# The first stage of a gated cross-attention block with routed experts, in another order: context, key-value weight, tanh, roots and value matmuls

## The chip, the cores and the metric

One core of one Trainium2 chip runs the whole kernel as one program. The metric is the device time of one execution in microseconds (us). Before the change it is 165.0 us, the median of three runs (163.84, 165.00 and 166.72).

## What is computed

A block of 16 sequences of 56 tokens (896 tokens, 256 channels) attends to the first 56 context rows of its sequence (the causal mask lets no later one count, so only 56 of 1500 are ever read), and then goes through a mixture of 32 experts with 4 chosen per token. Cut to what matters:

```python
x = x + tanh(g_xattn) * xattn(layernorm(x), ctx)      # Wq 256x256, Wkv 512x64, Wout 256x256, 16 heads of 16
x = x + tanh(g_ffn)   * ffn(layernorm(x))             # 4 of 32 experts (F = 128) and a shared expert (256)

def xattn(q, latent_kv):
    qp = q @ Wq.T
    k, v = split(latent_kv @ Wkv.T)
    scores = where(causal, q_h @ k_h.T / sqrt(16), min)
    return softmax(scores) @ v_h @ Wout.T
```

## The kernel before

It is written by hand as one program for each engine, with semaphores between them; each engine takes its instructions in the order of the code, so the order of the work is the order of the lines.

The sequences are taken in pairs: a tile t (0 to 7) holds two sequences on 2 x 64 partitions, 56 of each 64 in use. The first stage, about the first 32 us, prepares what attention needs: the layernorm of x (`h`), the transposed weights, and keys, queries and values for all tokens. Then a loop over the 8 tiles does scores, softmax, values, out projection and the sum with x, with the routing of the first half of the tokens beside it; then come the shared expert, 16 pairs of experts, and the sum of the parts.

The table `PRE` lists the jobs of the first stage: what TensorE makes, which engine copies it out of PSUM ("act" is ScalarE, "dve" is VectorE), and which PSUM bank holds it. `wkv` and `wq` are transposes of weights, `ctx` the transpose of the context, `k` key matmuls, `v` value matmuls, `h` transposes of four tiles of normalised x in all, `q` query matmuls. TensorE goes through the list up to `LATE`, then does the scores of tile 0, then the rest of the list (`fill_late`). ScalarE and VectorE each copy their own jobs in the order of the list, with other work of theirs in between (`copy_mine`).

The key-value weight comes in twice, side by side in the free dimension (`wkv_sb[:, :, two, :]`), so that one transpose leaves the same weight on both halves of the partitions: the two sequences of a pair are worked on by different halves.

For the layernorm VectorE takes the statistics of half the tiles (L1165, L1168), ScalarE guesses the inverse root as exp(-0.5 ln(var)) (`guess_rstd`, L933 and L935), VectorE corrects the guess in four small steps (`rstd_shift`, L1155 to L1158), and ScalarE applies it (`normalise_half`, L928, one instruction for each tile).
Inputs come over two DMA queues: SyncE's (x in two halves, Wout, gate weight and bias, then zeros and 12 MB of expert weights) and ScalarE's (key-value weight twice, context in two halves, Wq, the two gates, each gate spread over 128 partitions as 4 bytes each). `stay_warm(n, bank)` issues n transposes of the identity whose result nobody reads; GpSimd (`block_diagonal`, L458) spreads the keys of a tile into a block-diagonal form.

## Time and profile before

| | |
|---|---|
| median of three runs | 165.0 us (163.84 to 166.72) |
| time of the profiled execution | 165.21 us, of which its span is 163.7 us |
| mean granted TensorE clock | 0.982 of 2.4 GHz |
| TensorE (PE) busy | 138.7 us, 85% of the span |
| VectorE (DVE) busy | 101.0 us, 62% |
| ScalarE (ACT) busy | 66.0 us, 40% |
| GpSimd (POOL) busy | 57.0 us, 35% |
| chain that ended last | 58% TensorE, 18% VectorE, 10% DMA, 6% ScalarE |

All times in rows are us from the span's start, durations us unless marked ns. PEq, ACTq and SPq are the engines' own issuing of instructions and DMAs. PEld is TensorE's load of the stationary operand. A row of several instructions ("x4") begins with the first one and its duration is their busy time together; rows of one engine can overlap, as an instruction begins before the one ahead of it is drained.

### The profile page before, as it was taken

Reading aid. Unit: us, or ns where it says so; the run is one execution under the profiler, and the core shown is the slowest. Engines: PE = TensorE matmul, PEld = TensorE weight load, DVE = VectorE, ACT = ScalarE, POOL = GpSimd, SP = SyncE. Lnnn points to the kernel's source line nnn. Section 1 sums busy time; section 2 is a strip of 40 time slices with the busy share of each in tenths; the row PEclk is TensorE's granted clock in tenths of the full one; section 3 lists DMA queues with packets and bytes.
Section 4 is the critical chain, followed back from the end, with each engine's and each line's share of the span. In section 5 each row is a group of like instructions: output and inputs, shape, how many; then the busy total and the mean of one; then the engine's idle time right before and its main releaser. Section 6 shows DMA issues by size and latency. Waiting matters only on the chain.

```text
span 163.7 us, 3547 instructions
## 1 busy us (share of the span) xinstructions
PE 138.7 (85%) x1281; PEld 92.1 (56%) x1283; DVE 101.0 (62%) x339; ACT 66.0 (40%) x145; POOL 57.0 (35%) x86
## 2 busy tenths in 40 slices
PE   6839799999999957978889588979999999999740
PEld 6735546566777644854656356744444446768530
DVE  0313959767888856799689998112332245348992
ACT  0415977254554954633546032034444543212100
POOL 7874504422344000025000060777777770000000
PEclk9987999999999999999999999999999999999997
DMA  5999999999999999000007434234332233990006
GB/s 133 202 251 386 383 324 317 311 312 294 307 317 312 309 304 341 22 4 2 0 0 210 140 106 116 66 99 106 105 108 76 83 83 114 415 381 8 0 0 224
DMA packets 35726, 29.77 MB, mean 182 GB/s; under 512 B 4110, under 2 KB 34098, under 8 KB 35710
## 3 DMA queue, kind: packets, MB, share of 16 engines
q1 hardware_dynamic: 31422, 25.38, 52.0%
q0 software_dynamic: 1200, 3.00, 6.8%
q10 hardware_dynamic: 3088, 1.18, 3.6%
q8 instruction: 10, 0.16, 0.4%
q14 instruction: 6, 0.05, 0.1%
HBM read 22.27 MB, written 7.63 MB: 183 GB/s over the span
## 4 chain that ended last, share of the span: by engine, by line
PE 58%; DVE 18%; DMA 10%; ACT 6%; issue 3%; ACTq 1%; SPq 1%; DVEq 0%
PE bank L514 48%; PE bank L517 11%; DMA attn_room<-in_ctx 5%; DMA probs_room<-x_dram 3%; DVE w_sb L1444 3%; DMA x_dram<-x_sb 2%; ACT pT_room L924 2%; DVE w_sb L1445 2%; ACT rows L928 1%; DVE onehot L1418 1%; DVE probs_room L1465 1%; ACT hT L924 1%; DVE ob_lo L1436 1%; DVE st L1165 1%; DVE best L1268 1%
## 5 line engine op out<-in xcount | busy, mean ns | idle before, releaser
L458 POOL TENSOR_TENSOR kroom<-kT,rowmask 128x448 f32<-128x448 f32 x16 | 14.6, 932 | 16.7 <-PE bank L514 14.7
L1423 DVE TENSOR_TENSOR ctxT_room<-ctxT_room,bank 128x128 f32<-128x128 f32 x16 | 4.6, 288 | 24.9 <-ACT ctxT_room L1083 24.9
L483 POOL DMA_INDIRECT slot_room<-token_rows,token x16 | 16.4, 1024 | 9.3 <-DMA token_rows<-rows 4.7
L514 PE MATMUL bank<-w_sb,kroom 128*64 128x256 f32 x128 | 17.3, 391 | 0.7 <-ACT kroom L924 0.4
L924 ACT ACTIVATE pT_room<-bank 128x512 f32<-128x512 f32 x16 | 8.7, 595 | 13.0 <-PE bank L517 12.9
L514 PE MATMUL bank<-ob_hi,onehot 128*128 128x256 f32 x49 | 12.7, 296 | 1.1 <-DVE onehot L1418 1.1
L514 PE MATMUL bank<-hT,kT 128*128 128x448 f32 x32 | 12.9, 546 | 0.0
L514 PE MATMUL bank<-ob_lo,onehot 128*128 128x256 f32 x49 | 12.0, 282 | 0.0
L478 POOL TENSOR_TENSOR kroom<-eoh,entry_split 128x256 bf16<-128x256 bf16 x8 | 5.2, 675 | 18.8 <-DVE eoh L1292 18.8
L514 PEld LDWEIGHTS bank<-ob_hi,onehot 128*128 128x128 f32 x49 | 9.3, 190 | 3.5 <-issue 2.3
L1203 DVE TENSOR_REDUCE rowmax<-bank 128x8 f32<-128x448 f32 x16 | 9.3, 620 | 3.3 <-PE bank L514 3.2
L514 PEld LDWEIGHTS bank<-w_sb,kroom 128*64 128x64 f32 x128 | 7.9, 136 | 5.6 <-issue 3.3
L924 ACT ACTIVATE kroom<-bank 128x256 f32<-128x256 f32 (+1 forms) x18 | 7.2, 402 | 9.6 <-PE bank L517 9.5
L517 PE MATMUL bank<-ident,probs_room 128*128 128x128 f32 x80 | 10.8, 278 | 0.0
L514 PE MATMUL bank<-w_sb,ctxT_room 128*64 128x256 f32 x64 | 10.4, 404 | 0.0
L517 PEld LDWEIGHTS bank<-ident,probs_room 128*128 128x128 f32 x80 | 8.8, 141 | 2.6 <-issue 2.4
L514 PE MATMUL bank<-slot_room,pT_room 128*64 128x34 f32 x256 | 9.0, 225 | 1.4 <-ACT pT_room L924 1.4
L495 POOL DMA_INDIRECT parts<-kT,partrow x9 | 9.1, 1014 | 2.7 <-issue 2.4
L514 PEld LDWEIGHTS bank<-slot_room,pT_room 128*64 128x64 f32 x256 | 8.3, 138 | 3.1 <-issue 3.1
L1083 ACT ACTIVATE ctxT_room<-bank 128x128 f32<-128x128 f32 x16 | 4.4, 277 | 12.8 <-PE bank L514 12.8
L1210 DVE TENSOR_TENSOR probs_room<-bank,rowmax 128x448 f32<-128x448 f32 x16 | 9.2, 619 | 0.3
L514 PE MATMUL bank<-woutT,attn_room 128*128 128x256 f32 x32 | 8.9, 401 | 0.6 <-ACT attn_room L924 0.6
(158 smaller groups left out, 280.0 us busy)
## 6 DMA issues: line engine op xcount, KB each, us to landing
w_sb<-in_L_ffn_w SPq DMA_DIRECT2D x32, 256.0 KB, 5.4
w_sb<-in_L_ffn_w SPq DMA_DIRECT2D x8, 512.0 KB, 6.4
parts<-rows SPq DMA_DIRECT2D x1, 3584.0 KB, 15.8
w_sb<-parts SPq DMA_DIRECT2D x3, 1024.0 KB, 7.0
token_rows<-rows SPq DMA_DIRECT2D x4, 231.0 KB
x_dram<-x_sb SPq DMA_DIRECT2D x4, 224.0 KB
probs_room<-x_dram SPq DMA_DIRECT2D x1, 896.0 KB, 5.0
x_sb<-in_x SPq DMA_DIRECT2D x2, 256.0 KB
```

Source lines behind the costliest of these rows:

```text
L458: pool.tensor_tensor(sbv(kblk[:, t % 2, c, :], "p (b h k) -> p b h k", b=2, h=HPR), src.unsqueeze(2).to_broadcast([P, 2, HPR, S]), rowmask ...
L478: pool.tensor_tensor(EV[n][:, t - t0], EOH[n][:, t - t0].unsqueeze(2).to_broadcast([P, TOPK, 2, E]), entry_split[:, t].unsqueeze(3).to_bro ...
L483: pool.indirect_dma_start(out=gathered[:, i, :], out_offset=None, in_=token_rows, in_offset=bass.IndirectOffsetOnAxis(ap=token[:, i:i + 1] ...
L495: pool.indirect_dma_start(out=parts, out_offset=bass.IndirectOffsetOnAxis(ap=partrow[:, i:i + 1], axis=0), in_=obw[:, i % NOB, :], in_offs ...
L514: return nc.tensor.matmul(out_, lhsT, rhs, start=start, stop=stop, **kw)
L517: return nc.tensor.transpose(out_, in_, ident[0:in_.shape[0], 0:in_.shape[0]])
L924: return nc.scalar.activation(dst, src, ACT.Copy)
L1083: nc.scalar.activation(hid[:, i % 2, :], bank[UP_BANK][:, 0:F], ACT.Silu).then_inc(silu_done, 1)
L1203: ins = nc.vector.tensor_reduce(rowmax[:, c * HPC:(c + 1) * HPC], heads[c], AX.X, ALU.max)
L1210: ins = nc.vector.tensor_tensor(probs[:, t % 2, c * HPC:(c + 1) * HPC, 0:S], heads[c], rowmax[:, c * HPC:(c + 1) * HPC].unsqueeze(2).to_br ...
L1423: nc.vector.tensor_tensor(hid[:, i % 2, :], hid[:, i % 2, :], bank[UP_BANK][:, F:2 * F], ALU.mult).then_inc(hid_ready, 1)
L1444: link(nc.vector.tensor_tensor(p4[:, :, 0:2], p4[:, :, 0:2], p4[:, :, 2:4], ALU.add))
```

## The change

The context's two DMAs are issued ahead of the key-value weight's, the key-value weight is fetched once, and the two gates go ahead of Wq. ScalarE makes the second copy of the key-value weight in SBUF (`wkv_doubled`). On ScalarE the two gates' tanh, with its table load, is now ahead of all other work; the load for ln and exp follows it, and the other two loads are gone. In `PRE` the context is first, the key-value weight is copied by VectorE, the `h` jobs stand ahead of the first `v` jobs, and `LATE` now begins at `("v", 1, 0)`, so the second pair of value matmuls goes behind the scores of tile 0. The first half's normalisation is ahead of ScalarE's key copies, the second half's guess is ahead of its copy of Wq, and VectorE finishes the second half's roots ahead of the copies of `h`. The warming transposes are 28, 4 and 6 in place of 24, 12, 5 and 6.

```diff
@@ -267,7 +267,7 @@
         HALF = NTOK // 2
         ADD_AT = [NPAIR, NPAIR + 1, NPAIR + 2, NPAIR + 2]
-        NWARM = 24
+        NWARM = 28
         NWAIT = 8
         NIDENT, NEPS = 2, 3
         NCONST = 25
@@ -277,14 +277,14 @@
         PARTS = [(0, 2), (2, 4), (4, 6), (6, NC)]
-        PRE = [(("wkv",), "act", 0), (("ctx",), "act", 1), (("k", 0, 0), "act", 2), (("k", 0, 1), "act", 3),
-               (("k", 1, 0), "dve", 4), (("k", 1, 1), "dve", 5), (("wq",), "act", 6), (("v", 0, 0), "act", 7),
-               (("v", 0, 1), "act", 0), (("h", 0), "dve", 1), (("h", 1), "dve", 4), (("q", 0, 0), "dve", 5),
+        PRE = [(("ctx",), "act", 1), (("wkv",), "dve", 0), (("k", 0, 0), "act", 2), (("k", 0, 1), "act", 3),
+               (("k", 1, 0), "dve", 4), (("k", 1, 1), "dve", 5), (("wq",), "act", 6), (("h", 0), "dve", 1),
+               (("h", 1), "dve", 4), (("v", 0, 0), "act", 7), (("v", 0, 1), "act", 0), (("q", 0, 0), "dve", 5),
                (("q", 0, 1), "dve", 6), (("v", 1, 0), "dve", 2), (("v", 1, 1), "act", 3), (("h", 2), "act", 4),
                (("h", 3), "act", 5), (("wout",), "dve", 6), (("gate",), "act", 7), (("q", 1, 0), "dve", 4),
                (("q", 1, 1), "dve", 5)]
         JOBS = [job for job, _, _ in PRE]
-        LATE = JOBS.index(("h", 2))
+        LATE = JOBS.index(("v", 1, 0))
         LAST = len(PRE) - 1
         def wait_pre(eng, n):
@@ -522,7 +522,7 @@
                 dst = bank[PRE[n][2]]
                 kind = job[0]
                 if kind == "wkv":
-                    pe.wait_ge(wkv_in, 32)
+                    pe.wait_ge(wkv_doubled, 1)
                     for c in range(4):
                         last = tr(dst[:, c * P:(c + 1) * P], wkv_sb[:, c].rearrange("p two l -> p (two l)"))
                 elif kind == "ctx":
@@ -583,14 +583,11 @@
             pe.wait_ge(consts, NIDENT)
             stay_warm(NWARM, 7)
             for n, (job, _, _) in enumerate(PRE[:LATE]):
-                if job == ("ctx",):
-                    stay_warm(12, 7)
+                if job == ("wkv",):
+                    stay_warm(4, 7)
                 if job == ("k", 0, 0):
                     pe.wait_ge(zero_tile, 2)
-                    stay_warm(5, 7)
-                if job == ("h", 0):
-                    wait_job(pe, "ctx")
-                    stay_warm(6, 1)
+                    stay_warm(6, 7)
                 if job[0] != "v":
                     fill_pre(n, job)
                 elif job[2] == 0:
@@ -599,7 +596,11 @@
             def fill_late(first, last):
                 for n in range(first, last + 1):
-                    fill_pre(n, JOBS[n])
+                    job = JOBS[n]
+                    if job[0] != "v":
+                        fill_pre(n, job)
+                    elif job[2] == 0:
+                        fill_values(n, job[1])
             def scores(t):
@@ -911,14 +912,13 @@
         @block.scalar
         def _(act):
-            for two in range(2):
-                act.dma_start(wkv_sb[:, :, two, :], wkv.rearrange("(c p) l -> p c l", p=P)).then_inc(wkv_in, 16)
             ctx_v = ctx.rearrange("(t two) s c -> two s t c", two=2)
             for two in range(2):
                 act.dma_start(ctx_sb[two * BP:(two + 1) * BP, :, :], ctx_v[two, 0:BP]).then_inc(ctx_in, 16)
-            act.dma_start(wq_sb, wq.rearrange("(c p) n -> p c n", p=P)).then_inc(wq_in, 16)
+            act.dma_start(wkv_sb[:, :, 0, :], wkv.rearrange("(c p) l -> p c l", p=P)).then_inc(wkv_in, 16)
             act.dma_start(g_sb[:, 0:1], g_xattn.partition_broadcast(P)).then_inc(g_in, 16)
             act.dma_start(g_sb[:, 1:2], g_ffn.partition_broadcast(P)).then_inc(g_in, 16)
+            act.dma_start(wq_sb, wq.rearrange("(c p) n -> p c n", p=P)).then_inc(wq_in, 16)
             def copy(dst, src):
                 return nc.scalar.activation(dst, src, ACT.Copy)
@@ -934,7 +934,12 @@
                 act.wait_ge(log_ready, n + 1)
                 nc.scalar.activation(rstd[:, t0:t1], rstd[:, t0:t1], ACT.Exp, scale=-0.5).then_inc(guess_ready, 1)
+            nc.scalar.preload_act_table_set("exp_and_others")
+            act.wait_ge(g_in, 32)
+            nc.scalar.activation(tg_sb[:, :], g_sb[:, :], ACT.Tanh).then_inc(gates_done, 1)
             nc.scalar.preload_act_table_set("natural_log_exp_and_others")
+            act.wait_ge(wkv_in, 16)
+            copy(wkv_sb[:, :, 1, :], wkv_sb[:, :, 0, :]).then_inc(wkv_doubled, 1)
             def normalise_half(half):
                 act.wait_ge(stats1_ready, half + 1)
@@ -953,16 +958,12 @@
             copy_mine(0, JOBS.index(("ctx",)))
             act.wait_ge(consts, NEPS)
             guess_rstd(0, 0, NT // 2, 1)
+            normalise_half(0)
             copy_mine(JOBS.index(("k", 0, 0)), JOBS.index(("k", 0, 1)))
-            normalise_half(0)
-            copy_mine(JOBS.index(("wq",)), JOBS.index(("wq",)))
             guess_rstd(1, NT // 2, NT, 2)
-            copy_mine(JOBS.index(("v", 0, 0)), JOBS.index(("v", 0, 1)))
+            copy_mine(JOBS.index(("wq",)), JOBS.index(("v", 0, 1)))
             normalise_half(1)
             copy_mine(JOBS.index(("v", 1, 1)), JOBS.index(("h", 3)))
-            nc.scalar.preload_act_table_set("exp_and_others")
-            act.wait_ge(g_in, 32)
-            nc.scalar.activation(tg_sb[:, :], g_sb[:, :], ACT.Tanh).then_inc(gates_done, 1)
             def normalise_x1(n):
@@ -1028,8 +1029,6 @@
                     exp_scores(i)
                 if i == 0:
                     copy_mine(JOBS.index(("gate",)), LAST)
-                if i == ROUTED[0][1] + 1:
-                    nc.scalar.preload_act_table_set("natural_log_exp_and_others")
                 if first:
                     for later in range(2, MAXR):
                         copy_h2T(0, later)
@@ -1179,14 +1178,14 @@
                         copy_pre(n, PRE[n][0], nc.vector.tensor_copy).then_inc(pre_dve, 1)
             half_statistics(0)
-            finish(rstd_shift(0, NT // 2, stats1_ready))
-            copy_mine(0, JOBS.index(("k", 1, 1)))
+            first = rstd_shift(0, NT // 2, stats1_ready)
+            next(first, None)
+            copy_mine(JOBS.index(("wkv",)), JOBS.index(("wkv",)))
+            finish(first)
             half_statistics(1)
-            second = rstd_shift(NT // 2, NT, stats1_ready)
-            next(second, None)
-            copy_mine(JOBS.index(("h", 0)), JOBS.index(("h", 1)))
-            finish(second)
-            copy_mine(JOBS.index(("q", 0, 0)), JOBS.index(("v", 1, 1)))
+            copy_mine(JOBS.index(("k", 1, 0)), JOBS.index(("k", 1, 1)))
+            finish(rstd_shift(NT // 2, NT, stats1_ready))
+            copy_mine(JOBS.index(("h", 0)), JOBS.index(("q", 0, 1)))
             def turn(routing):
```

Three places show how the instructions move. The first is the head of ScalarE's program, before the change: `kroom` holds the key-value weight (its natural and its transposed form), `attn_room` the context as it comes in, `pT_room` Wq, `ctxT_room` the transposed context, `rstd` the roots, `probs_room` the normalised x.

```order
L915 DMA kroom<-in_L_xattn_Wkv_expand 128x4x64 x2
L918 DMA attn_room<-in_ctx 64x8x64 x2
L919 DMA pT_room<-in_L_xattn_Wq 128x2x256
L920 DMA g_sb<-in_g_xattn 128x1
L921 DMA g_sb<-in_g_ffn 128x1
L937 ACT_TABLE_LOAD
L924 ACTIVATE kroom<-bank 128x512 [waits pre_filled]
L924 ACTIVATE ctxT_room<-bank 128x448 [waits pre_filled]
L933 ACTIVATE rstd<-mv,eps_col 128x4 [waits variance_ready,consts]
L935 ACTIVATE rstd<-rstd 128x4 [waits log_ready]
```

The same place after the change:

```order
L917 DMA attn_room<-in_ctx 64x8x64 x2
L918 DMA kroom<-in_L_xattn_Wkv_expand 128x4x64
L919 DMA g_sb<-in_g_xattn 128x1
L920 DMA g_sb<-in_g_ffn 128x1
L921 DMA pT_room<-in_L_xattn_Wq 128x2x256
L937 ACT_TABLE_LOAD
L939 ACTIVATE tg_sb<-g_sb 128x2 [waits g_in]
L940 ACT_TABLE_LOAD
L924 ACTIVATE kroom<-kroom 128x4x64 [waits wkv_in]
L924 ACTIVATE ctxT_room<-bank 128x448 [waits pre_filled]
L933 ACTIVATE rstd<-mv,eps_col 128x4 [waits variance_ready,consts]
L935 ACTIVATE rstd<-rstd 128x4 [waits log_ready]
```

The wait for the gates (`g_in`) now stands ahead of every copy of ScalarE, with a second table load and the copy of the weight between it and the context's copy.

The second place is TensorE between the transposes of Wq and the scores of tile 0, as a difference: `pT_room` is Wq, `probs_room` the `h` jobs, `kroom,ctxT_room` a `v` pair, `hT,kroom` a `q` pair, `causal` and `kroom,qT` the scores.

```order
 L517 MATMUL bank<-ident,pT_room 128x128 x4
+L517 MATMUL bank<-ident,probs_room 128x128 x8
 L514 MATMUL bank<-kroom,ctxT_room 64x128 x16
-L517 MATMUL bank<-ident 128x128 x6
-L517 MATMUL bank<-ident,probs_room 128x128 x8
 L514 MATMUL bank<-hT,kroom 128x448 x4
+L514 MATMUL bank<-causal,ident_bf 128x448 x2
+L514 MATMUL bank<-kroom,qT 64x224 x8
 L514 MATMUL bank<-kroom,ctxT_room 64x128 x16
-L514 MATMUL bank<-causal,ident_bf 128x448 x2
-L514 MATMUL bank<-kroom,qT 64x224 x8
```

The `h` transposes go ahead of the first `v` pair, and the scores of tile 0 ahead of the second.

The third place is VectorE around the key copies (`kT`) and the copies of `h` (`hT`), before the change:

```order
L315 COPY kT<-bank 128x4x112 [waits pre_filled] x2
L1165 BN_STATS st<-x_sb 128x6 [waits x_in1]
L1165 BN_STATS st<-x_sb 128x6 x3
L1168 BN_AGGR mv<-st 128x2 [waits dve_chain]
L1168 BN_AGGR mv<-st 128x2 x3
L1151 TENSOR_SCALAR rs_a<-mv 128x4 [waits variance_ready]
L327 COPY hT<-bank 128x2x224 [waits pre_filled] x2
L1155 SCALAR_TENSOR_TENSOR rs_b<-rstd 128x4 [waits guess_ready,dve_chain]
L1156 TENSOR_TENSOR rs_b<-rs_b,rs_a 128x4 [waits dve_chain]
L1157 SCALAR_TENSOR_TENSOR rstd<-rs_b,rstd 128x4 [waits dve_chain]
L1158 SCALAR_TENSOR_TENSOR shift<-mv,rstd 128x4 [waits dve_chain]
```

And after it, from the key copies on:

```order
L315 COPY kT<-bank 128x4x112 [waits pre_filled,variance_ready]
L315 COPY kT<-bank 128x4x112 [waits pre_filled]
L1150 TENSOR_SCALAR rs_a<-mv 128x4
L1154 SCALAR_TENSOR_TENSOR rs_b<-rstd 128x4 [waits guess_ready,dve_chain]
L1155 TENSOR_TENSOR rs_b<-rs_b,rs_a 128x4 [waits dve_chain]
L1156 SCALAR_TENSOR_TENSOR rstd<-rs_b,rstd 128x4 [waits dve_chain]
L1157 SCALAR_TENSOR_TENSOR shift<-mv,rstd 128x4 [waits dve_chain]
L327 COPY hT<-bank 128x2x224 [waits pre_filled] x2
```

The statistics of the second half went ahead of the key copies, and the four root steps now stand ahead of the copies of `h`.

## Rows read from the trace of the kernel before

**Rows 1.** The page's first line: the span.
```profile
span 163.7 us, 3547 instructions
```
**Rows 2.** Chain that ended last, in order of time: start, duration, what.
```profile
2.57 8.22 DMA attn_room<-in_ctx
...
19.69 4.28 PE bank L514 x40
23.99 1.46 PE bank L514 x18
25.45 1.70 PE bank L517 x14
```
**Rows 3.** Timeline, ScalarE's DMA issues: start, duration, line, what.
```profile
1.84 1.38 ACTq L918 DMA_DIRECT2D attn_room<-in_ctx  x2
3.25 0.88 ACTq L919 DMA_DIRECT2D pT_room<-in_L_xattn_Wq  x1
...
4.68 0.50 ACTq L921 DMA_DIRECT2D g_sb<-in_g_ffn  x1
```
**Rows 4.** Tile attn_room: its transfers' time from issue to landing.
```profile
DMA to landing us min/median/max: 6.7/7.5/8.2
```
**Rows 5.** DMA issues of the first 16 us: KB each, median us to landing.
```profile
pT_room<-in_L_xattn_Wq ACTq DMA_DIRECT2D x1, 256.0 KB, 8.6
...
g_sb<-in_g_ffn ACTq DMA_DIRECT2D x1, 0.5 KB, 8.3
```
**Rows 6.** Timeline, ScalarE's work: start, duration, line, what, idle before.
```profile
14.56 0.98 ACT L924 ACTIVATE kT<-bank 128x448 f32<-128x448 f32 x2 [1.89 <-PE bank L514]
15.43 2.07 ACT L928 ACTIVATE probs_room<-x_sb,shift,rstd 128x256 f32<-128x256 f32 x4
...
24.07 1.21 ACT L924 ACTIVATE slot_room<-bank 64x512 f32<-64x512 f32 x2 [0.78 <-PE bank L514]
...
27.07 1.28 ACT L963 ACT_TABLE_LOAD   x1
28.37 0.20 ACT L965 ACTIVATE tg_sb<-g_sb 128x2 f32<-128x2 f32 x1
```
**Rows 7.** Timeline, TensorE: warming transposes, keys, the second value pair.
```profile
6.03 1.47 PE L517 MATMUL bank<-ident 128*128 128x128 f32 x12
...
11.46 1.27 PE L517 MATMUL bank<-ident 128*128 128x128 f32 x5
12.67 2.71 PE L514 MATMUL bank<-ctxT_room,kroom 64*128 64x448 f32 x8
...
22.87 1.10 PE L514 MATMUL bank<-kroom,ctxT_room 64*64 64x128 f32 x32
```
**Rows 8.** Windows: stretch, us, busy (instructions) PE, PEld, DVE, ACT, POOL; PEclk; DMA; GB/s.
```profile
11.50:14.50 3.00, 3.00 (x12) 1.85 (x12) 0.64 (x4) 0.93 (x3) 1.28 (x7) 0.50 1.11 374
```
**Rows 9.** Timeline, VectorE: a root step, copies of h, q and Wout.
```profile
13.38 0.16 DVE L1158 SCALAR_TENSOR_TENSOR shift<-mv,rstd 128x4 f32<-128x4 f32 x1
...
18.40 1.15 DVE L327 COPY hT<-bank 128x448 f32<-128x448 f32 x2
...
19.46 0.39 DVE L1155 SCALAR_TENSOR_TENSOR rs_b<-rstd 128x4 f32<-128x4 f32 x1
19.88 0.86 DVE L1156 TENSOR_TENSOR rs_b<-rs_b,rs_a 128x4 f32<-128x4 f32 x1
...
22.98 0.62 DVE L318 COPY qT<-bank 128x448 f32<-128x448 f32 x1 [0.88 <-PE bank L514]
...
27.97 0.68 DVE L322 COPY woutT<-bank 128x512 f32<-128x512 f32 x1
```
**Rows 10.** Timeline, GpSimd: the block-diagonal keys of one tile.
```profile
18.90 1.82 POOL L458 TENSOR_TENSOR kroom<-kT,rowmask 128x448 f32<-128x448 f32 x2
```
**Rows 11.** Timeline, the tile loop: ScalarE's third load and the statistic behind it.
```profile
53.88 1.28 ACT L1032 ACT_TABLE_LOAD   x1
...
55.05 0.18 DVE L1247 BATCH_NORM_AGGREGATE mv<-st 128x2 f32<-128x6 f32 x1
```

2 lines of the change are left out of this document (1 added, 1 removed).

## The prediction

> **What bounds the kernel now.** I read the chain of work that ended last first, then the timeline of each engine over the first 40 us, then the landing of the DMAs behind it, and last the tile loop, to see which of its waits would take up a shift.
>
> The page's first line gives a span of 163.7 us [rows 1]; the execution took 165.21 us, so 1.5 us lie outside the span and stay as they are. The median of the runs shown is 165.0, and I carry differences over to that. The chain begins with the context's transfer, from 2.57 to 10.79 [rows 2]. TensorE has by then done all it could: twelve warming transposes from 6.03 end at 7.50 [rows 7], and it stands until the context has landed. From then on TensorE carries the chain, first at the lower of its two clock levels: granted 0.50, 1.2 GHz, from 11.5 to 14.5 [rows 8], after that idle stretch. The query matmuls start at 19.69, the scores of tile 0 at 23.99, and from 25.45 transposes follow up to 27.15, when the second half's query matmuls begin [rows 2]. In the tile loop TensorE is the engine that the others wait for, so what the first stage gains or loses up to the start of that loop I take to pass to the end unchanged.
>
> **The change, part by part.** *The gates.* ScalarE's issues show two context transfers, the first starting at 1.84 [rows 3]; they land 6.7 and 8.2 us after issue [rows 4], so at 8.5 and 10.8. They are the third and fourth transfer of their queue, 128 KB each. Now the context is first and second, and the key-value weight is third. The gates are the fourth and fifth, and their tanh stands at the head of ScalarE's program. ScalarE's whole first stage now waits for them. Before, Wq, issued at 3.25, landed after 8.6 us, at 11.85, and the second gate, issued at 4.68, after 8.3, at 12.98 [rows 3, 5], so two gates behind a transfer cost 1.13 us. Third place then 1.13 more gives 8.5 + 1.1 = 9.7 as one bound; the landing of the old fourth place, a far larger transfer than a gate, gives 10.8 as the other. I take the middle, 10.2.
>
> *From the gates to the keys.* Tanh 0.20 and a table load 1.28 [rows 6]. The load ahead of the tanh lies in the wait and costs nothing. The copy of the weight, 256 elements a partition, has no row: it lies between the tanh's 0.20 for two elements and the 0.49 of one key copy of 448 (0.98 for two) [rows 6]; I take 0.40, nearer the latter. With 0.1 for the hand-overs it ends at 12.2. A row of ScalarE's own bears on the load: the old one runs from 27.07 to 28.35 and the tanh begins at 28.37, with nothing between [rows 6].
>
> The Trainium skill, "ScalarE: Activation LUTs", section "What ACT_TABLE_LOAD costs", puts a switch of set at about 2.66 us, the load's 1283 ns and a drain of some 1380; by that the sum would be 1.4 higher, and the trace agrees only with the load.
>
> TensorE then stands still from about 7.5 to 12.2, longer than before, so I expect the lower clock again. Four transposes of the weight at 0.25 each (five took 1.27 [rows 7]) end at 13.2. VectorE's copy of 512 columns takes 0.68 [rows 9], to 13.9. Six warming transposes take 1.5, to 14.7, and stand ahead of the keys in TensorE's order. So the keys start at 14.7, where they started at 12.67 [rows 7], 2.0 later. At the full clock a warming transpose takes 0.12 (twelve took 1.47 [rows 7]): the keys would start at 13.4. The early context buys nothing, as its copy is behind all this on ScalarE.
>
> *From the keys to the queries.* VectorE corrects the first roots after its copy of the weight, at 13.9: four steps of 0.16 and their hand-overs [rows 9], 0.75, to 14.65. ScalarE normalises four tiles in 2.07, to 16.75, and copies two keys in 0.98, to 17.7 [rows 6]; two small instructions for the second guess, about the tanh's 0.20 each, and hand-overs bring it to 18.3. The keys end at 14.7 + 2.7 = 17.4, and VectorE's last key copy, also about 0.6, at 18.0, in time for that. Then come the second half's four root steps, now ahead of the copies of `h`. Undisturbed they end at 19.05. In the trace two of the four took 0.39 and 0.86 in place of 0.16 [rows 9], and the second ended as GpSimd's spreading of keys, 1.82 us from 18.90, did [rows 10]. In the new order that spreading starts at about 17.3, when the first key of each kind is copied, and runs to 19.2, over the root steps: I add 0.7 (0 and 0.9, the excess of the two, are the bounds). The copies of `h`, 1.15 [rows 9], end at 20.95, and the queries start at 21.05 in place of 19.69 [rows 2]: 1.35 later, bounds 0.65 and 1.55 for one landing of the gates. Moving the `h` transposes ahead of the values and taking six warming transposes out spares TensorE time, but VectorE's copies of `h` set this point.
>
> *The scores.* Before, the second value pair followed the queries, 22.87 to 23.97 [rows 7], over the last query copy, 22.98 to 23.60 [rows 9]. The scores can now start at that copy's end, 23.65 where it was 23.99: 0.35 gained.
>
> *The values behind the scores.* Their 1.10 is now in front of the second half's query matmuls. More: those need ScalarE's copies of `h` 2 and 3, which now come behind its copies of the value pair, 1.21 [rows 6]. From the end of the scores: 1.10 + 1.21 + 0.98 (two copies of 448 columns, as for the keys) + 0.1 = 3.4. Before it was 27.15 - 25.45 = 1.70 [rows 2]. So 1.7 is lost if ScalarE is late as reckoned, 1.10 if TensorE alone decides; I take 1.6, as TensorE's other transposes there fill no more than part of it.
>
> *The loads taken away.* The one at 27.07 and its tanh delayed only the softmax of tile 0, whose transposes TensorE reached well after. The one in the loop ends at 55.16, and the statistic that the next instruction waits for at 55.23 [rows 11]. Both were hidden; worth 0, at most 0.1. The 128 KB less of weight counts only through the places in the queue above.
>
> **Sum.** 1.35 - 0.35 + 1.6 = 2.6 us longer: 167.8 for the profiled execution's kind, and 167.6 against the median of 165.0, 1.6% slower. The gates' bounds add -0.5 or +0.6.
>
> **Rivals.**
>
> *The gates land in time (not slower).* They are 4 bytes a partition, and could slip in beside the weight, at 8.5 or before. Each us earlier gives one back, and if TensorE then keeps the full clock, the keys gain 1.3 more. Landing at 8.5 with the full clock: -1.7 and -1.3 from the sum, 164.6. It turns at a landing of about 8.7 with the full clock, or 7.6 without. For it: in the trace the second gate lands only 1.13 behind Wq. Against: the third place of the queue itself took to 8.5. A gain over 2% would need the gates near 5.5, where only the first two transfers can be.
>
> *One transfer's time later (slower by over 2%).* The gates fall behind a further transfer of the other queue; the fourth place's 10.8 and 1.1 more is 11.9, 1.7 above my value: 169.3. For it: each further transfer of ScalarE's queue landed later than the one ahead. Against: the gates are the smallest transfers there, and the fourth place is the slowest that a row shows.
>
> *A switch of table costs more than its load (slower by over 2%).* The load for ln and exp now stands between tanh and weight copy, where every engine waits. If ScalarE had to empty itself for it, at the price of one more load, the sum is 2.6 + 1.3, 168.9. Against: the 0.02 between load and tanh in the row above. The Trainium skill, "ScalarE: Activation LUTs", same section, is the rule for it.
>
> *The stage's slack takes it up (no change).* If GpSimd's work stays clear of the root steps, the low clock does not come and ScalarE's value copies hide behind the transposes: 2.6 - 0.7 - 0.6 - 1.3 = 0.0, 165.0.
>
> **Chances.** My forecast, gates between 9.7 and 10.8 and most of the terms: 0.52. Gates in time: 0.14. A transfer later: 0.18. Costlier switch: 0.04. Slack: 0.12. The range that leaves out no more than 2 in 10 goes from 165.0, the slack case, to 169.4, just over the late one; the likeliest alone is 166.3 to 168.7. Slower by over 2% means above 168.3, about what a measurement of this kernel can tell from no change: the two late cases, 0.22, and the upper part of my own, 0.08: 0.30. Faster by over 2%, below 161.7, needs what no row supports: 0.04. The rest, 0.66, is within 2%.
>
> **What would show it.** Right: after the change ScalarE's first work is a tanh at about 10.2, released by the gates, and the weight's copy ends at 12.2; the context's transposes are done by 7.5, yet its copy comes after 12; TensorE's clock is 0.50 when the keys start at about 14.7; queries at 21, with root steps of more than 0.16 just ahead; the scores of tile 0 at 25, and a wait for ScalarE's `h` copies ahead of the second half's queries at about 29.8. Wrong: a tanh before 8.7, or keys before 13, or queries before 19.7; then the first stage is shorter and the sum changes sign. If the tile loop starts late by these 2.6 us but the end does not, the loop had slack that I did not see.

## The result, and the profile after

The changed kernel takes 173.57 us (median, 171.58 to 174.72), the kernel before 165.02 in the same comparison: a ratio of 1.049, with an interval of 1.043 to 1.055. The ratio leaves out executions more than 1.5% above the fastest of their kernel, while the medians hold them all. The change makes the kernel about 5% slower. The prediction said 167.6 and a range up to 169.4; it named the right side and most of the places, but four of its terms on the way to the queries were too small, a gain that it counted on did not come, and none of its rivals reached this time.

| | before | after |
|---|---|---|
| profiled execution, its span | 165.21, 163.7 us | 171.9, 170.4 us |
| mean granted TensorE clock | 0.982 | 0.968 |
| TensorE / VectorE / ScalarE / GpSimd busy, us | 138.7 / 101.0 / 66.0 / 57.0 | 139.6 / 102.2 / 64.5 / 57.2 |

The busy times hardly moved: the 6.7 us of span are waits. The profiled execution is 1.7 us under the median; a second profile of the same kernel (further down, "The changed kernel again") shows another execution.

From the page of the changed kernel, the span and the clock in 40 slices:

```profile
span 170.4 us, 3529 instructions
...
PEclk9995799999999999999999999999999999999995
```

The chain that ended last, in order of time (start, duration, what), answers to [rows 2]:

```profile
3.73 7.88 DMA g_sb<-in_g_ffn
...
11.86 1.28 ACT L940
...
13.15 0.42 ACT kroom L924
...
13.62 2.39 PE bank L517 x10
16.01 3.34 PE bank L514 x8
...
20.56 0.66 DVE rs_a L1150
...
21.24 0.86 DVE rs_b L1154
...
22.13 0.87 DVE rs_b L1155
...
23.38 1.08 DVE hT L327 x2
...
24.59 3.26 PE bank L514 x8
27.85 0.02 issue
27.87 0.64 DVE qT L318
28.51 0.35 issue
28.86 2.40 PE bank L514 x50
...
31.28 0.60 ACT slot_room L924
...
32.52 0.99 ACT hT L924 x2
...
33.64 4.74 PE bank L514 x26
```

Before the change TensorE carried the chain from 10.83 to 15.43 and again from 19.69 on. Between the two stood VectorE, with both key copies behind the keys' end, the second half's statistics and the copies of `h`; the opening of the prediction took this part for TensorE's as well:

```profile
12.74 2.69 PE bank L514 x8
15.43 1.14 DVE kT L315 x2
16.56 1.32 DVE st L1165 x4
...
18.49 0.42 DVE hT L327
```

The chain now goes from the second gate's transfer over ScalarE, TensorE, VectorE, TensorE and ScalarE: each engine waits for the one ahead. The second half's queries start at 33.64 where they started at 27.20, 6.44 later, and the span is 6.7 longer: as predicted, what the first stage lost passed to the end.

ScalarE's timeline (start, duration, line, what, in brackets the idle time before) shows the wait for the gates at the head, and the second table load with nothing behind it, as in [rows 6]:

```profile
11.64 0.20 ACT L939 ACTIVATE tg_sb<-g_sb 128x2 f32<-128x2 f32 x1 [5.64 <-DMA g_sb<-in_g_ffn]
11.86 1.28 ACT L940 ACT_TABLE_LOAD   x1
13.15 0.42 ACT L924 ACTIVATE kroom<-kroom 128x256 f32<-128x256 f32 x1
```

TensorE's timeline: context transposed early, then idle until the weight's copy, and idle again ahead of the queries [rows 7]:

```profile
7.88 0.66 PE L517 MATMUL bank<-ident,attn_room 128*128 128x128 f32 x4 [1.00 <-DMA attn_room<-in_ctx]
...
13.62 1.11 PE L517 MATMUL bank<-ident,kroom 128*128 128x128 f32 x4 [4.65 <-ACT kroom L924]
...
15.94 3.36 PE L514 MATMUL bank<-ctxT_room,kroom 64*128 64x448 f32 x8
...
24.59 3.25 PE L514 MATMUL bank<-hT,kroom 128*128 128x448 f32 x8 [2.73 <-DVE hT L327]
```

The windows (columns as in [rows 8]) give the lower clock level, 0.50, for the whole stretch around the keys; the idle 4.65 us precede it:

```profile
14.50:19.00 4.50, 4.50 (x16) 2.30 (x14) 2.94 (x13) 2.84 (x7) 0.19 (x1) 0.50 1.09 387
```

VectorE's second root steps [rows 9]:

```profile
20.48 0.73 DVE L1150 TENSOR_SCALAR rs_a<-mv 128x4 f32<-128x4 f32 x1
21.24 0.85 DVE L1154 SCALAR_TENSOR_TENSOR rs_b<-rstd 128x4 f32<-128x4 f32 x1
22.13 0.86 DVE L1155 TENSOR_TENSOR rs_b<-rs_b,rs_a 128x4 f32<-128x4 f32 x1
23.02 0.16 DVE L1156 SCALAR_TENSOR_TENSOR rstd<-rs_b,rstd 128x4 f32<-128x4 f32 x1
```

And GpSimd's spreading of keys beside them [rows 10]:

```profile
20.11 0.93 POOL L458 TENSOR_TENSOR kroom<-kT,rowmask 128x448 f32<-128x448 f32 x1 [0.36 <-DVE kT L315]
20.98 0.20 POOL L467 MEMSET probs_room<- 128x128 f32 x1
21.14 1.82 POOL L458 TENSOR_TENSOR kroom<-kT,rowmask 128x448 f32<-128x448 f32 x2
```

GpSimd's memset ends at 21.18, its next two pieces of spreading (0.91 each) at 22.05 and 22.96; the three long root steps end at 21.21, 22.09 and 22.99, each 0.03 to 0.04 behind one of these.

### The profile page after: what moved, and what is told of

The parts are those of the page before. It is cut to its first block, busy times and chain, and to the rows that moved or that the text cites. A ratio compares the mean times of both kernels' runs of the same rounds, so it can differ in the third digit from the quotient of the medians.

```text
span 170.4 us, 3529 instructions
## 1 busy us (share of the span) xinstructions
PE 139.6 (82%) x1272; PEld 92.5 (54%) x1274; DVE 102.2 (60%) x340; ACT 64.5 (38%) x144; POOL 57.2 (34%) x86
## 4 chain that ended last, share of the span: by engine, by line
PE 57%; DVE 23%; ACT 8%; DMA 5%; issue 3%; ACTq 2%; DVEq 0%
PE bank L514 47%; PE bank L517 10%; DMA g_sb<-in_g_ffn 5%; DVE w_sb L1443 2%; ACT hT L924 2%; ACT pT_room L924 2%; DVE w_sb L1444 1%; DVE best L1267 1%; DVE qT L1370 1%; ACT rows L928 1%; DVE score L1261 1%; DVE onehot L1417 1%; ACTq L917 1%; DVE probs_room L1464 1%; DVE ob_lo L1435 1%
## 5 line engine op out<-in xcount | busy, mean ns | idle before, releaser
L517 PE MATMUL bank<-ident,probs_room 128*128 128x128 f32 x80 | 10.8, 278 | 0.0
L924 ACT ACTIVATE kroom<-bank 128x256 f32<-128x256 f32 (+1 forms) x17 | 6.6, 391 | 9.9 <-PE bank L517 9.8
L514 PE MATMUL bank<-hT,kroom 128*128 128x448 f32 x16 | 6.8, 555 | 3.5 <-DVE hT L327 2.7
```

The lines of the kernel that those rows point to most:

```text
L514: return nc.tensor.matmul(out_, lhsT, rhs, start=start, stop=stop, **kw)
L517: return nc.tensor.transpose(out_, in_, ident[0:in_.shape[0], 0:in_.shape[0]])
L924: return nc.scalar.activation(dst, src, ACT.Copy)
```

## The experiments

Each part was put back, or one suspected cost taken away. Times are medians; "2nd queries" is the start of the second half's query matmuls in the profile, 27.20 before the change and 33.64 after. The ratio is to the kernel before in the same comparison: 165.0 us for the first row, 165.4 for the next four, 164.9 for the four behind them, then 164.3 and 165.0 for two each. Gains in the medians are against the changed kernel's 173.57. In the four runs from "tanh late" to "values ahead" the gates landed at 9.9 to 10.8 in place of 11.61, so their medians hold an earlier landing besides the part that was put back; what a part is worth is read from the stretch behind the landing.

| run | us | ratio, interval | queries from, length | 2nd queries |
|---|---|---|---|---|
| changed | 173.57 | 1.049 (1.043 to 1.055) | 24.59, 3.25 | 33.64 |
| tanh late | 169.42 | 1.023 (1.007 to 1.038) | 20.57, 4.64 | 31.01 |
| kept busy | 173.35 | 1.054 (1.041 to 1.067) | 22.39, 4.94 | 33.13 |
| h first | 169.42 | 1.030 (1.019 to 1.041) | 20.53, 3.25 | 29.57 |
| values ahead | 169.95 | 1.027 (1.012 to 1.042) | 22.16, 4.94 | 31.34 |
| before, context's DMA first | 170.12 | 1.027 (1.013 to 1.042) | 23.16, 3.25 | 30.64 |
| before, weight once | 162.17 | 0.985 (0.977 to 0.993) | 16.39, 3.25 | 23.87 |
| the same, reordered | 163.66 | 0.993 (0.988 to 0.998) | 16.52, 3.25 | 24.00 |
| changed again | 173.18 | 1.055 (1.045 to 1.065) | 23.57, 4.94 | 34.48 |
| GpSimd held | 169.88 | 1.035 (1.028 to 1.042) | 22.58, 3.25 | 31.62 |
| three parts undone | 164.48 | 0.998 (0.993 to 1.002) | 18.15, 3.25 | 25.62 |
| gates' DMAs first | 169.61 | 1.029 (1.015 to 1.042) | 20.42, 4.94 | 31.16 |
| weight's DMA first | 172.35 | 1.047 (1.036 to 1.057) | 23.71, 4.94 | 34.62 |

**Tanh late.** The changed kernel with tanh and table loads where they were.

```diff
-            nc.scalar.preload_act_table_set("exp_and_others")
-            act.wait_ge(g_in, 32)
-            nc.scalar.activation(tg_sb[:, :], g_sb[:, :], ACT.Tanh).then_inc(gates_done, 1)
             nc.scalar.preload_act_table_set("natural_log_exp_and_others")
...
             copy_mine(JOBS.index(("v", 1, 1)), JOBS.index(("h", 3)))
+            nc.scalar.preload_act_table_set("exp_and_others")
+            act.wait_ge(g_in, 32)
+            nc.scalar.activation(tg_sb[:, :], g_sb[:, :], ACT.Tanh).then_inc(gates_done, 1)
...
+                if i == ROUTED[0][1] + 1:
+                    nc.scalar.preload_act_table_set("natural_log_exp_and_others")
```

> The changed kernel, with the tanh and the three table loads back in their old places; all else of the change stays. Theory A (the gates): ScalarE's wait for the gates, until 11.64, and the load behind it, 1.28, hold the weight's copy, which began at 13.15. The weight itself, issued at 2.51, landed 8.5 us later, at 11.0, so its copy should now begin at 11.05, and the keys about 2.1 earlier than 15.94, at 13.8; the queries follow by about 2, and the time falls from 173.6 to about 171.4. Rival (the place in the DMA queue): the weight's landing at 11.0 is itself what is late, and most of the loss stays: not more than 2.1 of some 8 us come back. Rival (the clock alone): keys start earlier but run as slowly, and the queries gain under 1.

Measured: 169.42, 4.2 less, more than expected. The weight's copy began at 9.49, as the weight landed, 3.66 earlier than in the changed kernel:

```profile
9.49 0.42 ACT L924 ACTIVATE kroom<-kroom 128x256 f32<-128x256 f32 x1 [3.69 <-DMA kroom<-in_L_xattn_Wkv_expand]
```

About 1.6 of the 3.66 is an earlier landing of the weight itself (9.4 in place of 11.0). The wait for the gates with the table load behind it costs the rest, 2.1 us, in the changed kernel's trace, and would cost 2.9 in this one, where the gates landed at 10.8. The keys began at 12.65, as early as before the change. The queries then came at 20.57, for the most part at the lower clock (4.64), after TensorE had stood 3.37 us. So the wait is not all of the loss: with the keys back in time the kernel is still 2.3% slower than before.

**Kept busy.** 36 warming transposes in place of 4 between context and weight.

```diff
-                    stay_warm(4, 7)
+                    stay_warm(36, 7)
```

> The changed kernel, with 36 warming transposes in place of 4 between the context's and the weight's transposes, so that TensorE, which stood from 8.97 to 13.62, has work up to about 12.9. Theory B (the clock): the weight's transposes (1.11), the six warming ones (1.49) and the keys (3.36) ran at half the clock; at the full one they take about 0.6, 0.8 and 1.7. The keys then start about 1.0 earlier, at 14.9, and end at 16.6 in place of 19.3; the queries start 1.5 to 2.5 earlier than 24.59 and the time falls to about 171.5. Rival (ScalarE's and VectorE's steps set the queries whatever the keys cost): the keys end 2.5 earlier, the queries under 1 earlier, time above 172.7.

Measured: 173.35, no gain. The keys ran at the full level, 1.84 us in place of 3.36, and ended 3.34 earlier, at 15.96 (0.95 of it is the gates' earlier landing). The queries began only 2.20 earlier, at 22.39, as four of VectorE's root steps took 0.80 to 0.85 here, and after 3.53 idle us they took 4.94. What the clock gave back at the keys went to VectorE's steps and to the clock at the queries.

**h first.** VectorE copies `h` ahead of the second root steps, as before the change.

```diff
-            finish(rstd_shift(NT // 2, NT, stats1_ready))
-            copy_mine(JOBS.index(("h", 0)), JOBS.index(("q", 0, 1)))
+            second = rstd_shift(NT // 2, NT, stats1_ready)
+            next(second, None)
+            copy_mine(JOBS.index(("h", 0)), JOBS.index(("h", 1)))
+            finish(second)
+            copy_mine(JOBS.index(("q", 0, 0)), JOBS.index(("q", 0, 1)))
```

> The changed kernel, with VectorE's copies of h ahead of the second half's root steps again, as before the change. Theory C: the root steps, of which three took 0.73, 0.85 and 0.86 beside GpSimd's spreading of keys, delay the copies of h, which the queries wait for: the copies begin at about 21.3 in place of 23.30, the queries 2.0 to 2.4 earlier, time about 171.4. Rival: the copies of h meet the same slowdown or wait for the transposes, and the queries gain under 0.5.

Measured: 169.42. From the end of the weight's copy to the queries it is 8.65 us (11.88 to 20.53), where it was 11.02 (13.57 to 24.59): 2.37 less. The rest of what this profile gained is an earlier landing of the gates, the tanh at 9.95.

**Values ahead.** The second value pair ahead of the scores again.

```diff
-        LATE = JOBS.index(("v", 1, 0))
+        LATE = JOBS.index(("h", 2))
...
-            copy_mine(JOBS.index(("h", 0)), JOBS.index(("q", 0, 1)))
+            copy_mine(JOBS.index(("h", 0)), JOBS.index(("v", 1, 1)))
```

> The changed kernel, with the second value pair ahead of the scores of tile 0 again (LATE back to the job h 2, VectorE's copy of that pair back behind the queries). From the start of the scores to the second half's queries it took 4.78 us, against 3.21 before the change. Theory D: the values behind the scores cost that 1.57, less 0 to 0.35 that the earlier scores gain: time 172.0 to 172.4. Rival: ScalarE's and VectorE's later copies take up the difference and nothing comes back.

Measured: 169.95. From the scores' start to the 2nd queries it is 3.21 us (28.13 to 31.34) in place of 4.78: 1.57, the predicted 1.6. The whole difference is 3.6 in the median; in this profile the gates landed 1.5 us earlier as well (tanh at 10.13), so the 1.57 of the stretch is the figure to keep.

**Before, with the context's DMA first.** The kernel before, its two context DMAs issued ahead of the two of the weight, nothing else.

```diff
-            for two in range(2):
-                act.dma_start(wkv_sb[:, :, two, :], wkv.rearrange("(c p) l -> p c l", p=P)).then_inc(wkv_in, 16)
             ctx_v = ctx.rearrange("(t two) s c -> two s t c", two=2)
...
+            for two in range(2):
+                act.dma_start(wkv_sb[:, :, two, :], wkv.rearrange("(c p) l -> p c l", p=P)).then_inc(wkv_in, 16)
```

> The kernel before, with only the order of ScalarE's DMAs changed: the context's two ahead of the key-value weight's two; TensorE still takes the weight first. Theory E (the place in the queue): after the change the context landed by 7.9 and the weight, third, at 11.0, no earlier than the fourth transfer before (10.8), as the queue's first packets are seen about 1 us later. Here the weight's second transfer, fourth again, lands at 11.5 to 12.5; its transposes, ScalarE's copy and the keys follow, the keys at 13.5 to 14.5 in place of 12.67, time 166 to 168. Rival (the order of the same four transfers costs nothing): the fourth lands at 10.8, keys within 0.5 of 12.67, time 165.

Measured: 170.12, 2.7% slower than the kernel before, and 2 us more than expected. TensorE's order still begins with the weight, and its transposes waited for the weight until 11.55:

```profile
11.55 1.11 PE L517 MATMUL bank<-ident,kroom 128*128 128x128 f32 x4 [4.60 <-DMA kroom<-in_L_xattn_Wkv_expand]
```

The twelve warming transposes behind them then took 2.77 us at the lower clock, and the keys began at 17.07. The 2nd queries come 3.44 us later than before the change. The rest of this profile's 4.8 lies behind the first stage, where the granted clock was 0.68 from 65 to 70 us.

**Before, with the weight once.** The kernel before, the weight still first but fetched once; VectorE copies the second half at the head of its program.

```diff
...
-            for two in range(2):
-                act.dma_start(wkv_sb[:, :, two, :], wkv.rearrange("(c p) l -> p c l", p=P)).then_inc(wkv_in, 16)
+            act.dma_start(wkv_sb[:, :, 0, :], wkv.rearrange("(c p) l -> p c l", p=P)).then_inc(wkv_in, 16)
...
-                    pe.wait_ge(wkv_in, 32)
+                    pe.wait_ge(wkv_doubled, 1)
...
+            dve.wait_ge(wkv_in, 16)
+            nc.vector.tensor_copy(wkv_sb[:, :, 1, :], wkv_sb[:, :, 0, :]).then_inc(wkv_doubled, 1)
```

> The kernel before, with one edit: the key-value weight is fetched once, still first of ScalarE's queue, and VectorE, idle there, copies it to the other half. Theory E: the context becomes second and third and lands where the third did, at 8.5; TensorE stands only 1 us, the clock stays full, the keys start at 9.5 to 10.5 in place of 12.67 and take under 2.0; the time falls by 2 to 4, to 161 to 163. Rival (one transfer fewer frees nothing, as after the change): the context lands at about 10.5, time 165.

Measured: 162.17, faster than both kernels, 1.5% under the kernel before (0.7 to 2.3%). The weight lands 2.4 us after issue, the copy is done before the context has landed, and one transfer less stands ahead of the context. TensorE stands 0.52 us ahead of the context's transposes in place of 3.33, and the keys run at the full level (1.87 in place of 2.71): keys at 9.63, 3.0 earlier than before. VectorE's and TensorE's rows:

```profile
3.24 2.38 DVE L1181 COPY kroom<-kroom 128x256 f32<-128x256 f32 x1 [3.24 <-DMA kroom<-in_L_xattn_Wkv_expand]
```

```profile
8.25 0.66 PE L517 MATMUL bank<-ident,attn_room 128*128 128x128 f32 x4 [0.52 <-DMA attn_room<-in_ctx]
...
9.63 1.87 PE L514 MATMUL bank<-ctxT_room,kroom 64*128 64x448 f32 x8 [0.18 <-ACT ctxT_room L923]
```

**The same, reordered.** The run before, with the order changes that could still be thought useful.

```diff
-               (("k", 1, 0), "dve", 4), (("k", 1, 1), "dve", 5), (("wq",), "act", 6), (("v", 0, 0), "act", 7),
-               (("v", 0, 1), "act", 0), (("h", 0), "dve", 1), (("h", 1), "dve", 4), (("q", 0, 0), "dve", 5),
+               (("k", 1, 0), "dve", 4), (("k", 1, 1), "dve", 5), (("wq",), "act", 6), (("h", 0), "dve", 1),
+               (("h", 1), "dve", 4), (("v", 0, 0), "act", 7), (("v", 0, 1), "act", 0), (("q", 0, 0), "dve", 5),
...
-                if job == ("h", 0):
-                    wait_job(pe, "ctx")
-                    stay_warm(6, 1)
...
+            normalise_half(0)
             copy_mine(JOBS.index(("k", 0, 0)), JOBS.index(("k", 0, 1)))
-            normalise_half(0)
...
+            half_statistics(1)
             copy_mine(0, JOBS.index(("k", 1, 1)))
-            half_statistics(1)
```

> The kernel of the run before this one, with three orders of the change added: ScalarE normalises the first half ahead of its key copies, the jobs h stand ahead of the first value pair (and six warming transposes are gone), VectorE takes the second half's statistics ahead of its key copies; its root steps stay behind the copies of h, the second value pair ahead of the scores, the tanh where it was. Theory: these orders save time once the gates and the root steps are not in the way: queries 1 to 2 earlier than in that run, time 160 to 162. Rival: VectorE's copies of h set the queries either way, under 0.5 between the two.

Measured: 163.66, beside 162.17 for the run without them: no gain. From the keys' start to the queries it is 6.43 us (10.09 to 16.52) in place of 6.76 (9.63 to 16.39), within what the rival said: the `h` transposes came earlier on TensorE and there waited 0.82 us for VectorE's copy of the keys. That this run is slower does not come from its first stage: the two profiles differ by 0.13 at the 2nd queries and by 2.0 in the span, and from 60 to 65 us the granted clock was 0.81 here and 1.00 in the run without.

**The changed kernel again**, unedited, for a second profile.

> The changed kernel once more, unedited, for its scatter: gates were seen landing at 9.95 to 11.64 in kernels with the same DMAs. [...] Another profile shows another landing, and the stretch from the weight's copy to the queries within 1 of 11.0. Rival: landing and stretch repeat, and the spread lies behind the first stage.

Measured: 173.18. The landing hardly moved, with the tanh at 11.41 in place of 11.64, and from the end of the weight's copy to the queries it is 10.22 us in place of 11.02. The queries took 4.94 us:

```profile
23.57 4.94 PE L514 MATMUL bank<-hT,kroom 128*128 128x448 f32 x8 [2.88 <-DVE hT L327]
```

```profile
23.50:28.50 5.00, 4.93 (x8) 2.17 (x8) 0.62 (x1) 1.77 (x4) 0.00 (x0) 0.66 1.13 308
```

The mean granted clock of that stretch is 0.66, against 1.00 in the first profile of the same kernel. The keys, in turn, took 2.47 in place of 3.36. So of the 1.69 us that the queries took longer 0.84 is left at the 2nd queries, and 0.9 in the span (171.3). Nothing was edited: the low stretches of the clock move from one execution to the next. Of the sixteen executions of this kernel on record, the five with a mean granted clock of 0.968 or 0.969 took 171.6 to 172.6, the eleven with a lower one 172.0 to 174.7. Where in them the low stretch lay is known for the two profiles alone.

**GpSimd held.** The changed kernel, with GpSimd's spreading of keys behind VectorE's copies of `h`.

```diff
+            wait_job(pool, "h", 1)
             for t in range(NT):
                 block_diagonal(t)
```

> The changed kernel, with one edit: GpSimd spreads no keys before VectorE's copies of h are out. In the changed kernel VectorE's second root steps took 0.73, 0.85, 0.86, 0.16 us (20.48 to 23.18), and each of the three long ones ended as a spreading of GpSimd's did. My theory: GpSimd's work beside them is what lengthens them. Then the four steps take 0.16 each and about 0.7 together, the copies of h and the query matmuls come about 1.9 us earlier after the end of the weight's copy, and the time is about 171.6 (170.5 to 172.5). Rival: VectorE's steps are long by themselves or by the hand-overs; then they stay at 0.7 to 0.9 and the time stays at 173.5. Second rival: the gain is given back, as GpSimd's spreading ends later and the scores of tile 0 wait for it: the steps are short and the time stays at 173.5.

Measured: 169.88, 3.7 less, and more than expected. The profiles have 2.0 of it (a span of 168.4 in place of 170.4), both with the full clock at the queries (3.25 us, here after 0.83 idle in place of 2.73). All four executions lie within 0.5 us. The other 1.7 has the size by which the changed kernel's median lies above its first profile; that it is the lower clock at the queries, spared here by the shorter stand, is likely, but not shown. The root steps are all short now:

```profile
20.43 0.16 DVE L1151 TENSOR_SCALAR rs_a<-mv 128x4 f32<-128x4 f32 x1
20.62 0.16 DVE L1155 SCALAR_TENSOR_TENSOR rs_b<-rstd 128x4 f32<-128x4 f32 x1
20.82 0.16 DVE L1156 TENSOR_TENSOR rs_b<-rs_b,rs_a 128x4 f32<-128x4 f32 x1
```

The weight's copy began at 13.14, as in the changed kernel, and the queries at 22.58, 2.01 earlier. The scores of tile 0 did not wait for the later spreading. So GpSimd's work beside them is what lengthened the steps.

The Trainium skill, "SBUF — State Buffer", section "SBUF: two separate sides", says that GpSimd shares a pair of SBUF ports with VectorE's operations in two-port modes or, where GpSimd's instruction reads SBUF, with two SBUF inputs, that whichever comes first holds it for its whole instruction, and that the other blocks. The trace agrees for the two steps with two inputs: 0.85 and 0.86 beside the spreading, 0.16 without it. The step of 0.73 has one input and ended behind GpSimd's memset; in which mode it ran no run here shows.

VectorE's copies out of PSUM kept their length beside the spreading: the two copies of `h` took 1.14 from 16.86 on in "three parts undone", where GpSimd worked from 15.99 to 19.73.

**Three parts undone.** The changed kernel with the edits of "tanh late", "h first" and "values ahead" together.

```diff
-        LATE = JOBS.index(("v", 1, 0))
+        LATE = JOBS.index(("h", 2))
...
-            finish(rstd_shift(NT // 2, NT, stats1_ready))
-            copy_mine(JOBS.index(("h", 0)), JOBS.index(("q", 0, 1)))
+            second = rstd_shift(NT // 2, NT, stats1_ready)
+            next(second, None)
+            copy_mine(JOBS.index(("h", 0)), JOBS.index(("h", 1)))
+            finish(second)
+            copy_mine(JOBS.index(("q", 0, 0)), JOBS.index(("v", 1, 1)))
```

> The changed kernel with three of its parts put back together: tanh and its table loads behind the first stage, the copies of h ahead of the second roots, the second value pair ahead of the scores. What stays of the change: the context ahead of the weight in the queue, the weight fetched once and copied by ScalarE. One at a time the three gave back 4.1, 4.1 and 3.6 us of 173.6. If they add up, the time is about 161.8. My theory: they don't, as part of each was another clock level or another landing of the gates; from the stretches of the traces (weight's copy ends at 9.9 as with the late tanh, then 8.65 to the queries, 3.25 or 4.94 for them, 4.3 to the second half's queries) that point comes at 26.1 to 27.8, where it is 27.2 before the change, so 164 to 165.8. Rival: the context ahead of the weight costs by itself what it cost in the kernel before, 5 us; then 168 to 170.

Measured: 164.48, a ratio of 0.998 (0.993 to 1.002): the three together are the whole loss. Alone they gave 4.2, 4.2 and 3.6, 11.9 in all, together 9.1. The three single runs also had the gates 0.8 to 1.7 earlier than the changed kernel; here they landed at 11.6 again, and nothing waited for them. How much of the overlap is this and how much the clock no run separates. What stays of the change here (the context first, the weight fetched once as third transfer and copied by ScalarE, the new orders of `h`, of the first normalisation and of the second statistics) is worth nothing either way. The weight once and first, copied by VectorE, is worth 1.5%.

**Gates' DMAs first.** The changed kernel, the gates' two DMAs ahead of the context's.

```diff
+            act.dma_start(g_sb[:, 0:1], g_xattn.partition_broadcast(P)).then_inc(g_in, 16)
+            act.dma_start(g_sb[:, 1:2], g_ffn.partition_broadcast(P)).then_inc(g_in, 16)
             ctx_v = ctx.rearrange("(t two) s c -> two s t c", two=2)
...
-            act.dma_start(g_sb[:, 0:1], g_xattn.partition_broadcast(P)).then_inc(g_in, 16)
-            act.dma_start(g_sb[:, 1:2], g_ffn.partition_broadcast(P)).then_inc(g_in, 16)
```

> The changed kernel with the two gates' DMAs issued ahead of the context's and the weight's; all else as it is. In the changed kernel the gates, fourth and fifth, landed at 11.6 and held ScalarE's whole program. My theory: it is their place in the queue that makes them late, not their 128 pieces of 4 bytes. Then they land by about 4, the tanh stands right behind its table load at about 6, and the weight's copy waits for the weight alone, which is now last of the three: 10 to 11.5 in place of 13.15, so the time falls by 1.7 to 3.2, to 170.4 to 171.9. Rival: such small pieces land late in any place (after 8); then the tanh comes at 9 or later, the copy at 11 or later, and the time is 172 or more.

Measured: 169.61, 4.0 less, 0.8 under the expected stretch. ScalarE's rows:

```profile
5.65 0.20 ACT L939 ACTIVATE tg_sb<-g_sb 128x2 f32<-128x2 f32 x1
...
10.23 0.42 ACT L924 ACTIVATE kroom<-kroom 128x256 f32<-128x256 f32 x1 [3.08 <-DMA kroom<-in_L_xattn_Wkv_expand]
```

The gates landed 3.0 and 4.3 us after issue, in place of 7.2 and 7.9, and the tanh waited for nothing. So their place made them late, not their small pieces; the weight, now last of the three, lands at 10.2 and sets the keys. The keys ran at the full clock (1.84), the queries again did not (4.94).

The Trainium skill, "DMA: Bandwidth & Descriptors", section "Queues, rings and completion order", says that each DMA engine takes the descriptors of one queue in the order of that queue. The trace agrees: the same two transfers took 3.0 and 4.3 us at the head and 7.2 and 7.9 behind three others.

**Weight's DMA first.** The changed kernel, its one weight DMA ahead of the context's.

```diff
+            act.dma_start(wkv_sb[:, :, 0, :], wkv.rearrange("(c p) l -> p c l", p=P)).then_inc(wkv_in, 16)
             ctx_v = ctx.rearrange("(t two) s c -> two s t c", two=2)
...
-            act.dma_start(wkv_sb[:, :, 0, :], wkv.rearrange("(c p) l -> p c l", p=P)).then_inc(wkv_in, 16)
```

> The changed kernel with the one weight DMA issued ahead of the context's; the gates stay fourth and fifth, all else as it is. With the kernel before and one weight the weight landed at 3.2 and the context at 8.2. My theory: the weight lands at about 3.3 and the context near 8.2 again, but ScalarE stands at the gates' wait until about 11, so the weight's copy starts at 12.3 to 13.2 and the time stays at 172.5 to 173.7: an early weight is worth nothing behind the tanh. Rival: the place of the weight behind the context is itself what costs; then the keys start 3 us or more earlier and the time is below 170.5.

Measured: 172.35 (171.21 to 172.86), just under the expected stretch: little or no gain. The weight landed 2.6 us after issue, and lay there until the tanh:

```profile
11.17 0.20 ACT L939 ACTIVATE tg_sb<-g_sb 128x2 f32<-128x2 f32 x1 [5.35 <-DMA g_sb<-in_g_ffn]
```

Behind a wait at the head of ScalarE's program an early weight is worth little or nothing.

## Why the prediction was wrong, point by point

- **The gates' landing: the step that failed first.** Predicted 10.2, bounds 9.7 to 10.8, from two landings of the old queue. Measured 11.61 (3.73 + 7.88). In five more profiles with the same list of transfers the tanh stood at 9.95, 10.13, 10.69, 11.41 and 11.62. Three of the six lie above the bounds, both profiles of the unedited kernel among them: the bounds took two landings of one trace for the spread of all. It cost 1.41 of the miss. That is nearly the rival "one transfer's time later", which gave 11.9 and 169.3: its place was right, and the rest of its sum too small. The rivals "gates in time" and "slack" fall with it. (By its own terms "gates in time" turned at a landing of 8.9, 10.2 less 1.3, not at 8.7; nothing hangs on it.)
- **From the gates to the keys.** Predicted 2.5 us from the copy's end to the keys, measured 2.37 (13.57 to 15.94), at the lower clock as predicted. The copy took 0.42 (predicted 0.40), and the table load hid nothing behind it: it ends at 13.14 and the copy starts at 13.15. The rival of a costlier switch falls.
- **The keys' length: mis-sized.** I carried over the 2.71 of [rows 7], of which only the first 1.8 us lie in the low stretch of [rows 8]. With the clock low until 19.0 they took 3.36: 0.65.
- **VectorE's key copies.** Predicted to end 0.6 after the keys, measured 1.26 (19.30 to 20.56): both copies came behind the keys' end, not one. 0.66. The trace before the change showed the same, 15.43 to 16.57 behind keys that ended at 15.38.
- **GpSimd beside the root steps: right in kind, mis-sized.** Predicted +0.7, bounds 0 and 0.9. From the key copies' end to the last root step it is 2.82 us (20.56 to 23.38), and 0.86 with GpSimd held (20.51 to 21.37): 1.96. The bound was the excess of two steps that [rows 9] happened to show; here three steps were held, each to the end of one of GpSimd's instructions.
- **The queries' start.** 24.59 in place of 21.05: 1.41, 0.65, 0.66 and 1.26 too late by the four terms above, less 0.4 by several smaller ones that came out shorter.
- **The scores: the gain did not come.** Predicted 0.35, measured 0.03 (queries to scores 4.27, before 4.30). The copy ends at 28.50 and the scores start at 28.86: a hand-over of 0.36 that the value matmuls had covered, and that I had set to 0.05.
- **The values behind the scores: right.** Predicted 1.6, measured 1.57 from the scores to the 2nd queries (4.78 against 3.21), and 1.57 in the run that undid it. The reason held too: ScalarE copies the values (31.28 to 32.49) ahead of `h`, and the queries start 0.14 behind its last copy of `h`.
- **The clock at the queries: missing from the sum.** I expected the lower level at the keys alone. In the second profile it came at the queries too, 1.69 us, with 0.89 given back at the keys. The medians lie 8.6 apart and the first profiles 6.7. How much of the other 1.9 is the clock at the queries stays open; a low stretch behind the first stage is the rival, as the profiles of "before, context's DMA first" and "the same, reordered" had one and took 1.1 and 1.8 us more from the 2nd queries to the end.
- **The loads and the tile loop.** The loads taken away gave nothing: from the 2nd queries to the end it is 136.8 us in the changed kernel and 136.8 in the run "tanh late", which has them back. The loop passed the shift on (136.5 before the change). Both as predicted.

In sum: 4.90 at the queries where 1.35 was predicted, -0.03 for -0.35, 1.57 for 1.6, so 6.44 at the 2nd queries and 6.7 in the span for 2.6, and 8.6 in the medians.

## What to carry to other kernels

An instruction that waits for a late, small input must not stand at the head of an engine's program: give its transfer the first place, or put the wait behind the work that is ready. When a stretch gets a new wait, reckon what lies behind it at the lower clock as well, and short VectorE steps on SBUF operands beside GpSimd at a whole GpSimd instruction each. The first place of a queue was early here for the weight and for the gates, not for the context, so it belongs to a transfer that gains by it and has much work waiting behind it.

## What was not expected

- **First place is worth little to one transfer and much to another.** One weight landed 2.4 and 2.6 us after issue when first, and 6.8 to 8.5 as third. The context's second half, by contrast, was on chip at 7.7 to 9.1 when first and at 8.2 to 8.6 behind one weight. Moving it ahead of one weight bought it nothing and cost the weight 5 us or more. Part of it is a late beginning: ScalarE's queue moved its first packets before 2.0 us in the kernel before, and none before 3.0 in the changed kernel. Why, no run here shows.
- **The same transfers land at different times from kernel to kernel.** In the four kernels of the first comparison the two context issues took 1.40 us and the gates landed by 10.9; in the changed kernel, its repeat, the run with GpSimd held and the one with three parts undone the issues took 1.67 and the gates landed at 11.4 to 11.6. The four ran on one chip, the last three on two others, so the chip may decide as well as the kernel: this stays open.
- **VectorE's copy of the weight was slow beside a GpSimd memset.** It took 2.38 us, from 3.24 to 5.62, and ended 0.15 behind GpSimd's memset; ScalarE made the same copy in 0.42. No run takes the memset away, so that it is the cause is not shown. The memset, in the run with the weight once:

```profile
1.75 3.72 POOL L414 MEMSET slot_room<- 128x4352 f32 x1
```

- **The low stretch of the clock moved rather than went.** Where a run brought the keys to the full level and left VectorE's order as changed (kept busy, gates' DMAs first), TensorE stood 3.5 us ahead of the queries, and these ran at the lower level for the most part: 4.94.
